# A fused AdaLN conditioning and top-2 mixture of experts: the flip of the next token group but one moved behind the second layer, with an earlier first gather

## The chip, the cores and the metric

The kernel runs on one core of a Trainium2 chip. A core has five engines that each work through a queue of instructions of their own, in the order in which the program wrote them: TensorE (PE in the rows: matmuls and transposes, PEld its weight loads), VectorE (DVE), ScalarE (ACT), GpSimd (POOL) and SyncE (SP, which here issues DMAs). Engines meet through semaphores only. The metric is the time of one execution on the device in microseconds.

## The reference

2048 tokens of width 256 are conditioned, a router picks two of eight experts for each, and the experts' sum is added to the input.

```python
def _ln(x, g, b): ...                       # layer norm over the last axis, scaled by g, shifted by b
h = _ln(x, pw_g[pathway_ids], pw_b[pathway_ids])
h = _ln(h, cp_g[compartment_ids], cp_b[compartment_ids])
t = _ln(x, tm_g[time_steps], tm_b[time_steps])
...                                          # m, n, r: x plus a row from a small MLP of a state; s: one more norm
cat = concatenate([w[0]*h, w[1]*t, w[2]*m, w[3]*n, w[4]*r, w[5]*s])
c = _ln(silu(cat @ int_W1 + int_b1) @ int_W2 + int_b2, int_g, int_be)

logits = c @ router_w.T + router_b           # 8 experts
topv, topi = top_k(logits, 2); gates = softmax(topv)
out = x + sum over e of gate_e * ((silu(c @ gate_w[e].T) * (c @ up_w[e].T)) @ down_w[e].T)   # F = 1024
```

## The kernel before, in words

**The front.** The tokens are worked in NG = 8 groups of GT = 2 tiles of 128 tokens. `groups` runs group 0 and 1, a loop on the engine for 2 to 5, then 6 and 7; each engine has its own function `group(g)`, and the order of its calls is the order of its queue. A group's way goes through all engines and is spread over several passes:

- VectorE takes the statistics of x (and of an older group's c), GpSimd makes `rstd` by a power (L441) and the shift (L447), and ScalarE writes the normalised x with `norm_x` (L672; in the opening VectorE has a `norm_x` of its own, L995).
- VectorE's `pathway` multiplies by the gathered pathway rows (L1008), adds (L1012) and takes statistics again (L1018 to L1027); GpSimd makes `rstd`, and ScalarE normalises that with `norm_h` (L664).
- TensorE turns the normalised x by four transposes (`flip_tokens`, L1424 through the helper `flip`) and the pathway part by four more (`flip_pathway`, the same line). ScalarE copies each out of its bank (`turned_x`, `turned_h`, both L678), and both transposes share one bank, so that one waits for the copy of the other.
- VectorE multiplies the copies by the gains (`gained`, L1038), ScalarE and GpSimd cut them into a high and a low half-precision part (`input_high` L749, `input_low` L507), and TensorE runs the first layer (L1455, L1459), with the gains (`gains_of`, L1417) and a part of x itself (`x_part`, L1447) beside it. ScalarE applies silu (L761), and TensorE runs the second layer (L1506, L1507).
- The result c is normalised by ScalarE (`norm_c`, L740), finished by GpSimd (`back_low` L521, `back_affine` L515, L517), written to DRAM, and turned for the router (`flip_c`, `route_logits` L1522).

**The early slots.** The experts work on slots of 128 gathered rows of one expert. The first four slots are chosen from early groups alone, so that they can start before the last group is routed: in group 6 VectorE counts and places them (L1141 to L1155) with TensorE's help (`count_early` L1539, `place_early` L1545), and `early_rows` (L1167) writes their row numbers. GpSimd gathers the rows by `gather_slot` (L526), TensorE turns them (`flip_rows`, L1532), VectorE copies them out (`rows_out`, L1162).

**The experts.** A slot takes gate and up (L1606), silu and product (L1205), and down (L1622). Expert weights arrive in pieces, cut by ScalarE (`split_high`, L730) and VectorE (`split_low`, L1077). The other slots are listed while the first ones run; `gate_rows` (L1317) on VectorE feeds matmuls that place the gates (L1662), in between matmuls of the early slots. The changed functions, word for word:

## Time and profile before

| what | value |
|---|---|
| median of 3 runs | 461.71 us (459.17 to 463.47) |
| the profiled execution | 462.41 us |
| its span | 460.0 us |
| mean granted clock of TensorE | 0.968 of full speed |
| busy in the span: TensorE | 408.2 us, 89% |
| VectorE | 276.4 us, 60% |
| GpSimd | 249.6 us, 54% |
| ScalarE | 215.6 us, 47% |

The span runs from the first to the last recorded instruction of the core, and times in the rows count from its start. Busy shares are averages over a front in which no engine is always busy and a long stretch of experts; which wait ends last in a stretch has to be read from that stretch.

### The profile page before, as it was taken

How to read it: one execution, taken by the hardware profiler on the slowest of the kernel's cores; microseconds unless marked ns; L12 is line 12 of the kernel's file. 1: busy time of each engine (PE TensorE's matmuls, PEld its weight loads, DVE VectorE, ACT ScalarE, POOL GpSimd, SP SyncE). 2: the span in 40 equal slices, each digit the busy share in tenths (PEclk: the TensorE clock that was granted, in tenths of full speed). 3: DMA queues.
4: the chain of work that ended last, by engine and by line, in shares of the span. 5: the costliest groups of instructions: out<-in, count | busy, mean ns of one | idle time of the engine just before them, and what ended most of it. 6: DMA issues, size and time to landing. Idle time of an engine off the chain costs nothing.

```text
span 460.0 us, 15024 instructions
## 1 busy us (share of the span) xinstructions
PE 408.2 (89%) x5132; PEld 376.2 (82%) x5132; DVE 276.4 (60%) x588; ACT 215.6 (47%) x375; POOL 249.6 (54%) x281
## 2 busy tenths in 40 slices
PE   0689699898868998999999999999999999999960
PEld 0457488677658998999999999999999999999950
DVE  2787787787847878655665566564665556433320
ACT  5714465656483532454454544545445455332320
POOL 4777687788675417767776776433323233242221
PEclk9999799999897999899999999999999999999995
DMA  8997161111123345547666566554544411111121
GB/s 275 328 383 264 61 239 48 46 46 58 57 68 93 97 117 165 148 124 180 152 170 153 148 152 160 131 128 117 97 115 111 91 13 20 18 11 23 11 23 12
DMA packets 24476, 53.50 MB, mean 116 GB/s; under 512 B 3622, under 2 KB 12198, under 8 KB 24140
## 3 DMA queue, kind: packets, MB, share of 16 engines
q1 hardware_dynamic: 15580, 36.92, 26.6%
q0 software_dynamic: 8432, 14.56, 15.8%
q10 hardware_dynamic: 432, 1.57, 0.9%
q8 instruction: 23, 0.38, 0.3%
q14 instruction: 9, 0.07, 0.1%
HBM read 46.35 MB, written 8.91 MB: 120 GB/s over the span
## 4 chain that ended last, share of the span: by engine, by line
PE 64%; DVE 12%; issue 8%; POOL 4%; ACT 4%; DMA 3%; SPq 1%; ACTq 0%; DVEq 0%; POOLq 0%
PE bank L1606 40%; PE bank L1622 19%; POOL rstd L441 2%; DMA w_lo<-in_gains 2%; PE bank L1532 2%; DVE area_n L1008 1%; ACT area_n L672 1%; DVE w_hi L1038 1%; DVE stats L1018 1%; PE bank L1662 1%; DVE w_lo L950 1%; DVE area_n L1012 1%; DMA out<-area_n,idx_end 1%; DVE w_lo L1077 1%; ACT w_hi L749 1%
## 5 line engine op out<-in xcount | busy, mean ns | idle before, releaser
L1606 PE MATMUL bank<-area_h,w_hi 128*128 128x128 f16 x2240 | 194.1, 220 | 1.7 <-DVE area_h L1162 1.3
L1606 PEld LDWEIGHTS bank<-area_h,w_hi 128*128 128x128 f16 x2240 | 153.4, 99 | 3.7 <-DVE area_h L1162 1.4
L1606 PE MATMUL bank<-area_h,w_lo 128*128 128x128 f16 x1120 | 155.1, 220 | 0.0
L828 ACT ACTIVATE area_h<-area_h 128x512 f16<-128x512 f32 x70 | 44.1, 630 | 131.4 <-DVE area_h L1205 117.4
L1622 PE MATMUL bank<-w_hi,area_h 128*128 128x256 f16 x560 | 103.0, 273 | 0.6 <-DVE area_h L1210 0.6
L1606 PEld LDWEIGHTS bank<-area_h,w_lo 128*128 128x128 f16 x1120 | 87.0, 99 | 0.0
L1077 DVE SCALAR_TENSOR_TENSOR w_lo<-staged,w_hi (+1 forms) x64 | 62.0, 1008 | 40.7 <-ACT w_hi L730 40.6
L1622 PE MATMUL bank<-w_lo,area_h 128*128 128x256 f16 x280 | 76.3, 273 | 0.0
L635 POOL DMA_INDIRECT out<-area_n,idx_now x33 | 58.7, 1778 | 28.9 <-POOL area_n L629 28.9
L1210 DVE TENSOR_TENSOR area_h<-area_h 128x512 f16<-128x512 f32 x70 | 49.1, 702 | 26.4 <-ACT area_h L828 26.4
L526 POOL DMA_INDIRECT area_x<-c_rows,gather_i x44 | 48.7, 1107 | 24.9 <-issue 23.8
L1622 PEld LDWEIGHTS bank<-w_hi,area_h 128*128 128x128 f16 x560 | 54.8, 98 | 6.5 <-DVE area_h L1210 0.9
L730 ACT ACTIVATE w_hi<-staged (+1 forms) x64 | 50.5, 835 | 16.6 <-issue 13.5
L1205 DVE SCALAR_TENSOR_TENSOR area_h<-bank,area_h 128x512 f32<-128x512 f32 x70 | 47.9, 685 | 10.0 <-PE bank L1606 9.0
L822 ACT ACTIVATE area_h<-bank 128x512 f32<-128x512 f32 x70 | 40.9, 584 | 15.7 <-PE bank L1606 15.0
L1162 DVE COPY area_h<-bank 128x512 f16<-128x512 f16 x36 | 15.2, 423 | 53.5 <-PE bank L1532 53.5
L627 POOL COPY idx_now<-scatter_i 128x1 int32 (+1 forms) x33 | 8.6, 260 | 60.5 <-DMA out<-area_n,idx_now 60.5
L629 POOL TENSOR_TENSOR area_n<-area_n,slot_gate 128x256 f32 (+1 forms) x33 | 22.0, 666 | 32.6 <-ACT area_n L836 32.3
L1455 PE MATMUL bank<-w_hi 128*128 128x256 f16 (+1 forms) x192 | 34.9, 285 | 2.0 <-POOL w_hi L507 2.0
L507 POOL TENSOR_TENSOR w_hi<-w_hi 128x512 f16<-128x512 f32 (+1 forms) x24 | 31.7, 1344 | 6.1 <-ACT w_hi L749 6.1
L1622 PEld LDWEIGHTS bank<-w_lo,area_h 128*128 128x128 f16 x280 | 27.4, 98 | 2.4
L441 POOL TENSOR_TENSOR rstd<-var_eps,neg_half 128x2 f32<-128x2 f32 (+1 forms) x19 | 16.5, 871 | 22.6 <-DVE neg_mean L987 12.4
(223 smaller groups left out, 530.6 us busy)
## 6 DMA issues: line engine op xcount, KB each, us to landing
staged<-in_moe_w SPq DMA_DIRECT2D x56, 384.0 KB
staged<-in_moe_w SPq DMA_DIRECT2D x2, 1536.0 KB, 15.2
c_rows<-w_lo SPq DMA_DIRECT2D x8, 256.0 KB, 2.2
area_h<-in_x SPq DMA_DIRECT2D x1, 1536.0 KB, 19.1
area_x<-in_x_cols SPq DMA_DIRECT2D x5, 256.0 KB, 2.8
w_lo<-in_int_w ACTq DMA_DIRECT2D x1, 768.0 KB, 6.8
w_hi<-in_mlp_w SPq DMA_DIRECT2D x1, 768.0 KB
area_x<-in_x_cols SPq DMA_DIRECT2D x1, 768.0 KB, 21.3
```

The costliest lines, as they stand in the source:

```text
L507: pool.tensor_tensor(in_lo[:, ds(g & 1, 1), cut].rearrange("p a k n -> p (a k) n"), inputs[:, cut], in_hi[:, ds(g & 1, 1), cut].rearrange( ...
L526: pool.indirect_dma_start(slot_x[:, s, :], None, table, bass.IndirectOffsetOnAxis(ap=gather_i[:, s:s + 1], axis=0))\
L635: pool.indirect_dma_start(out, bass.IndirectOffsetOnAxis(ap=idx_now[:], axis=0), y_now, None, compute_op=ALU.add).then_inc(scattered, 16)
L730: act.activation(w_hi[:, ds((q & (NBUF * NPC - 1)) * PW, PW)], staged[:, ds((q & (NPC - 1)) * PW, PW)], ACT.Copy, scale=W_SCALE).then_inc( ...
L822: act.activation(silu_g[:, h, :], ps_gate[h][:, :], ACT.Silu, scale=1.0 / W_SCALE).then_inc(silu_done, 1)
L828: act.activation(h_hi[:, h * HF:(h + 1) * HF, :], hidden[:, h, :].rearrange("p (c n) -> p c n", c=HF), ACT.Copy).then_inc(h_hi_done, 1)
L1077: v.scalar_tensor_tensor(w_lo[:, at], staged[:, ds((q & (NPC - 1)) * PW, PW)], W_SCALE, w_hi[:, at], ALU.mult, ALU.subtract).then_inc(lo_s ...
L1205: v.scalar_tensor_tensor(hidden[:, h, :], ps_up[h][:, :], H_SCALE / W_SCALE, silu_g[:, h, :], ALU.mult, ALU.mult).then_inc(hidden_done, 1)
L1210: v.tensor_tensor(h_lo[:, h * HF:(h + 1) * HF, :], hidden[:, h, :].rearrange("p (c n) -> p c n", c=HF), h_hi[:, h * HF:(h + 1) * HF, :], A ...
L1455: mm(ps_mid[f], w[:, n, k, f * P:(f + 1) * P], part, start=(n + k + i == 0 and not x_part_ahead(g)), stop=False)
L1606: last = mm(ps[:, f * P:(f + 1) * P], part[:, col:col + P], rows[:, xp * KC + k, :], start=(i == 0), stop=(i == 3 * KC - 1))
L1622: last = mm(y, hid[:, f, :], w[:, at:at + D], start=(f + i == 0), stop=(f == FC - 1 and i == 2))
```

## The change

Five things move; no computation is added or dropped.

- TensorE: `flip_tokens` of the next group but one stands behind `second_layer` of this one, where it stood at the head of the next pass. In the opening it stands ahead of `gains_of(2)`.
- ScalarE: `turned_x` of that group goes ahead of its `norm_h`, at the end of the pass, and no longer at the head of the next pass. Group 2's `norm_x` goes to VectorE, behind the second `gained` of group 1. In the last group `split_high(6)` moves ahead of `norm_c(6)`, `split_high(7)` ahead of `c_high(6)`.
- GpSimd: in the last group `gather_slot(0)`, with its two waits, comes first, ahead of the power and shift for c and of `back_low`.
- VectorE: in the last group two weight pieces are split ahead of the first `rows_out` and one behind it, where four were ahead; the fourth comes behind the ranking of group 6.
- VectorE: `gate_rows` is called ahead of `product(3, 0)`.

```diff
--- before.py
+++ after.py
@@ -530,6 +530,10 @@
             def group(g):
 
                 opening = isinstance(g, int) and g == 0
+                if not has(g + 1):
+                    pool.wait_ge(c_stored, 16 * (NE // GT))
+                    pool.wait_ge(early_gather, 1)
+                    gather_slot(0)
                 if not opening:
                     rstd_c_and_x(g - 1, g + 2, g * 2 + 5 if not isinstance(g, int) or g < NG - 1 else g * 2 + 4)
                 if opening:
@@ -538,10 +542,6 @@
                     gather_pw([14, 15])
                 if has(g - 2):
                     back_low(g - 2)
-                if not has(g + 1):
-                    pool.wait_ge(c_stored, 16 * (NE // GT))
-                    pool.wait_ge(early_gather, 1)
-                    gather_slot(0)
                 if has(g - 1):
                     back_affine(g - 1)
                 if not has(g + 1):
@@ -779,14 +779,14 @@
                     for k in range(KC):
                         silu(g, k)
                 else:
-                    if has(g + 1):
-                        turned_x(g + 1)
+                    if not has(g + 1):
+                        split_high(g - 1)
                     norm_c(g - 1)
                     silu(g, 0)
                 if has(g + 1):
                     turned_h(g + 1)
                     input_high(g + 1, 0, 2)
-                    if has(g + 2):
+                    if has(g + 2) and not opening:
                         norm_x(g + 2)
                 else:
                     spread_iota(1)
@@ -795,20 +795,23 @@
                     flip_c(g - 1)
                 if has(g + 1):
                     input_high(g + 1, 2, 3)
+                if not has(g + 1):
+                    split_high(g)
                 if not opening:
                     c_high(g - 1)
                 if isinstance(g, int) and g == 1:
                     act.wait_ge(stage_ready, NPC)
                     act.wait_ge(hot_ready, 2)
-                if not opening:
+                if not opening and has(g + 1):
                     split_high(g - 1)
                 if has(g + 2):
+                    turned_x(g + 2)
                     norm_h(g + 2)
                 elif has(g + 1):
                     act.wait_ge(h_step, NG * 6 - 4)
                     spread_iota(0)
                 else:
-                    for q in (g, NPC, NPC + 1):
+                    for q in (NPC, NPC + 1):
                         split_high(q)
 
             input_high(0, 0, 2)
@@ -1177,6 +1180,8 @@
                 if has(g + 1):
                     gained(g + 1, 0)
                     gained(g + 1, 1)
+                if opening:
+                    norm_x(2)
                 if has(g + 1) and not has(g + 2):
                     early_places()
                 if has(g - 2):
@@ -1190,9 +1195,10 @@
                 if has(g + 1) and not has(g + 2):
                     early_rows()
                 if not has(g + 1):
-                    for q in (g - 1, g, NPC, NPC + 1):
+                    for q in (g - 1, g):
                         split_low(q)
                     rows_out(0, x_first)
+                    split_low(NPC)
 
             groups(dve, group)
             variance_x_c(NG + 1, NG - 1)
@@ -1331,6 +1337,7 @@
             dve.wait_ge(consts_ready, 1)
             take_logits(NG - 2)
             rank(NG - 2)
+            split_low(NPC + 1)
             constants()
             product(0, 0, first=True)
             low_part(0, 0)
@@ -1358,9 +1365,9 @@
             low_part(2, 1)
             slot_experts()
             piece_table()
+            gate_rows()
             product(3, 0)
             low_part(3, 0)
-            gate_rows()
             split_low(NPC + 3)
             rows_out(4)
             product(3, 1)
@@ -1547,8 +1554,6 @@
 
             def group(g):
                 opening = isinstance(g, int) and g == 0
-                if has(g + 1) and not opening:
-                    flip_tokens(g + 1)
                 if opening:
                     opening_layer()
                 else:
@@ -1570,6 +1575,8 @@
                     pe.wait_ge(mid_ready, NG * KC)
                     flip_rows(0, early=True)
                 second_layer(g)
+                if has(g + 2):
+                    flip_tokens(g + 2)
                 if ahead:
                     x_part(g + 1, 1)
                 if opening:
```

TensorE, end of a pass of the loop of groups 2 to 5, before: second layer (L1506, L1507), part of x (L1447), logits (L1522), and then, behind the branch, the transposes of x for the next pass (L1424).

```order
L1506 MATMUL bank<-w_lo 128x256 x2
L1507 MATMUL bank<-w_lo,area_n 128x256
L1447 MATMUL bank<-area_x,w_lo 128x256 [waits x_tr_ready,mid_ready]
L1447 MATMUL bank<-area_x,w_lo 128x256
L1522 MATMUL bank<-router_g,w_hi 128x8 [waits router_ready,cflip_out]
L1522 MATMUL bank<-router_g,w_hi 128x8 x3
L337 UNCONDITIONAL_BRANCH
L337 ISA
L1424 MATMUL bank<-ident,area_n 128x128 [waits hturn_ready,xn_ready]
L1424 MATMUL bank<-ident,area_n 128x128 x3
```

The same place in the changed kernel, where the lines stand 7 further down (L1431 are the transposes, L1513 and L1514 the second layer, L1454 the part of x).

```order
L1513 MATMUL bank<-w_lo 128x256
L1514 MATMUL bank<-w_lo,area_n 128x256
L1513 MATMUL bank<-w_lo 128x256 x2
L1514 MATMUL bank<-w_lo,area_n 128x256
L1431 MATMUL bank<-ident,area_n 128x128 [waits hturn_ready,xn_ready]
L1431 MATMUL bank<-ident,area_n 128x128 x3
L1454 MATMUL bank<-area_x,w_lo 128x256 [waits x_tr_ready,mid_ready]
L1454 MATMUL bank<-area_x,w_lo 128x256
L1529 MATMUL bank<-router_g,w_hi 128x8 [waits router_ready,cflip_out]
L1529 MATMUL bank<-router_g,w_hi 128x8 x3
```

The four transposes, and their wait for the normalised x, have moved from behind the loop's branch to behind the second layer.

ScalarE, end of the loop and begin of group 6, before: the split of a weight piece (L730), `norm_h` (L664), the branch, `turned_x` (L678), `norm_c` (L740).

```order
L730 ACTIVATE w_hi<-staged 128x768
L664 ACTIVATE area_n<-area_n,shift,rstd 128x256 [waits hshift_ready]
L664 ACTIVATE area_n<-area_n,shift,rstd 128x256
L337 REGISTER_ALU
L337 COMPARE_AND_BRANCH
L678 ACTIVATE area_n<-bank 128x512 [waits xflip_done,h_step]
L740 ACTIVATE area_n<-bank,shift,rstd 128x256 [waits cflip_done,c_scaled,xc_shift_ready]
L740 ACTIVATE area_n<-bank,shift,rstd 128x256
```

The same in the changed kernel.

```order
L730 ACTIVATE w_hi<-staged 128x768
L681 ISA
L678 ACTIVATE area_n<-bank 128x512 [waits xflip_done,h_step]
L664 ACTIVATE area_n<-area_n,shift,rstd 128x256 [waits hshift_ready]
L664 ACTIVATE area_n<-area_n,shift,rstd 128x256
L337 REGISTER_ALU
L337 COMPARE_AND_BRANCH
L740 ACTIVATE area_n<-bank,shift,rstd 128x256 [waits cflip_done,c_scaled,xc_shift_ready]
L740 ACTIVATE area_n<-bank,shift,rstd 128x256
```

The copy L678 now stands ahead of the two instructions of `norm_h`, and `norm_c` is the first of the next pass.

GpSimd, from group 6's low parts (L507) into the last group, before; L526 is the gather of the first slot.

```order
L507 TENSOR_TENSOR w_hi<-w_hi 128x512 [waits in_hi_ready] x3
L441 TENSOR_TENSOR rstd<-var_eps,neg_half 128x2 [waits xc_var_ready]
L447 TENSOR_TENSOR shift<-neg_mean,rstd 128x2 [waits rstd_ready]
L521 TENSOR_TENSOR w_lo<-w_lo 128x2x256 [waits c_hi_ready]
L526 DMA area_x<-c_rows,gather_i 128x512 [waits early_gather,c_stored]
L515 TENSOR_TENSOR w_lo<-area_n,rows_sb 128x512 [waits c_lo_ready,c_hi_ready,cn_ready]
L517 TENSOR_TENSOR w_lo<-w_lo,rows_sb 128x512 [waits c_scaled]
```

The same in the changed kernel.

```order
L507 TENSOR_TENSOR w_hi<-w_hi 128x512 [waits in_hi_ready] x3
L526 DMA area_x<-c_rows,gather_i 128x512 [waits early_gather,c_stored]
L441 TENSOR_TENSOR rstd<-var_eps,neg_half 128x2 [waits xc_var_ready]
L447 TENSOR_TENSOR shift<-neg_mean,rstd 128x2 [waits rstd_ready]
L521 TENSOR_TENSOR w_lo<-w_lo 128x2x256 [waits c_hi_ready]
L515 TENSOR_TENSOR w_lo<-area_n,rows_sb 128x512 [waits c_lo_ready,c_hi_ready,cn_ready]
L517 TENSOR_TENSOR w_lo<-w_lo,rows_sb 128x512 [waits c_scaled]
```

The gather, with its waits for the row numbers and the stored rows, has moved ahead of power, shift and `back_low`.

## Rows read from the trace of the kernel before

**Rows 1.** TensorE's list of waits; columns: waiter <- releaser: total us, times, longest.

```profile
PE bank L1424 <- ACT area_n L678: 8.1, 5, 4.3
```

**Rows 2.** ScalarE timeline, loop pass of group 5; columns: start us, us, engine, line.

```profile
104.02 0.57 ACT L678 ACTIVATE area_n<-bank 128x512 f32<-128x512 f32 x1
105.84 1.02 ACT L740 ACTIVATE area_n<-bank,shift,rstd 128x256 f32<-128x256 f32 x2 [1.25 <-POOL shift L447]
```

**Rows 3.** VectorE timeline, the same pass.

```profile
101.77 0.16 DVE L1027 TENSOR_SCALAR neg_mean<-mean_var 128x2 f32<-128x2 f32 x1
...
104.82 1.28 DVE L1038 TENSOR_TENSOR w_hi<-area_n,bank 128x512 f32<-128x512 f32 x2 [0.43 <-ACT area_n L678]
...
109.95 1.42 DVE L1008 TENSOR_TENSOR area_n<-area_n,area_x 128x512 f32<-128x512 f32 x1 [1.51 <-ACT area_n L672]
...
114.68 0.16 DVE L1027 TENSOR_SCALAR neg_mean<-mean_var 128x2 f32<-128x2 f32 x1
```

**Rows 4.** GpSimd timeline, the same pass.

```profile
104.39 1.01 POOL L441 TENSOR_TENSOR rstd<-var_eps,neg_half 128x4 f32<-128x4 f32 x1 [1.40 <-DVE neg_mean L987]
...
109.67 4.28 POOL L507 TENSOR_TENSOR w_hi<-w_hi 128x512 f32 x3
```

**Rows 5.** VectorE timeline, the opening groups.

```profile
31.70 0.76 DVE L995 TENSOR_SCALAR area_n<-area_h,mean_var,rstd 128x256 f32<-128x256 f32 x2
...
41.26 1.29 DVE L1038 TENSOR_TENSOR w_hi<-area_n,bank 128x512 f32<-128x512 f32 x2
...
44.88 3.62 DVE L1008 TENSOR_TENSOR area_n<-area_n,area_x 128x512 f32<-128x512 f32 x1 [1.23 <-ACT area_n L672]
48.54 0.69 DVE L1012 TENSOR_TENSOR area_n<-area_n,area_x 128x512 f32<-128x512 f32 x1
```

**Rows 6.** GpSimd timeline, the opening.

```profile
44.56 3.38 POOL L507 TENSOR_TENSOR w_hi<-w_hi 128x512 f16<-128x512 f32 x3
```

**Rows 7.** TensorE timeline, end of the last group and the first expert matmul.

```profile
136.88 0.58 PE L1532 MATMUL bank<-ident,area_x 128*128 128x128 f16 x4 [3.33 <-DMA area_x<-c_rows,gather_i]
...
142.92 0.40 PE L1606 MATMUL bank<-area_h,w_hi 128*128 128x128 f16 x4 [1.30 <-DVE area_h L1162]
```

**Rows 8.** GpSimd timeline, the last group.

```profile
130.09 1.43 POOL L441 TENSOR_TENSOR rstd<-var_eps,neg_half 128x2 f32<-128x2 f32 x1 [1.50 <-DVE neg_mean L987]
...
133.08 1.04 POOL L526 DMA_INDIRECT area_x<-c_rows,gather_i  x1 [0.17 <-POOL w_lo L521]
```

**Rows 9.** ScalarE timeline, the last two groups.

```profile
127.77 0.83 ACT L730 ACTIVATE w_hi<-staged 128x768 f16<-128x768 f32 x1
...
131.83 1.02 ACT L740 ACTIVATE area_n<-bank,shift,rstd 128x256 f32<-128x256 f32 x2 [1.43 <-POOL shift L447]
...
134.90 0.48 ACT L761 ACTIVATE w_lo<-bank,cols 128x256 f32<-128x256 f32 x1
```

**Rows 10.** VectorE timeline, the last two groups.

```profile
117.59 1.28 DVE L1038 TENSOR_TENSOR w_hi<-area_n,bank 128x512 f32<-128x512 f32 x2 [0.97 <-issue]
...
128.53 0.15 DVE L1167 TENSOR_SCALAR gather_i<-bank 128x4 int32<-128x4 f32 x1
...
137.84 4.68 DVE L1077 SCALAR_TENSOR_TENSOR w_lo<-staged,w_hi 128x768 f16<-128x768 f32 x4 [5.94 <-ACT w_hi L730]
```

**Rows 11.** Busy time by stretch: length, PE, PEld, DVE, ACT, POOL (instructions), clock, DMA.

```profile
100.90:113.80 12.90, 11.06 (x85) 9.34 (x84) 10.27 (x33) 7.98 (x15) 10.13 (x11) 1.00 0.17 52
143.00:147.00 4.00, 4.00 (x44) 4.00 (x45) 2.17 (x21) 1.51 (x3) 1.17 (x3) 0.57 0.50 151
190.00:260.00 70.00, 70.00 (x1060) 67.68 (x1058) 41.12 (x61) 33.75 (x58) 50.58 (x50) 1.00 0.63 156
```

**Rows 12.** Timeline of all engines around the gate matmuls.

```profile
176.93 0.68 DVE L1205 SCALAR_TENSOR_TENSOR area_h<-bank,area_h 128x512 f32<-128x512 f32 x1
...
178.91 1.62 DVE L1317 TENSOR_TENSOR w_hi<-w_hi,vals 128x2816 f16<-128x2816 f16 x1
...
180.59 1.18 PE L1662 MATMUL bank<-w_hi 128*128 128x88 f16 x6 [1.33 <-DVE w_hi L1317]
```

## The prediction

> **What bounds the kernel now.** I read the list of TensorE's waits first, then the busy time by stretch, then the timelines of one pass of the group loop and of the last two groups. The profiled execution took 462.41 us around a span of 460.0; the median of the three runs shown is 461.71, 0.7 lower, and they lie between 459.17 and 463.47. From the first expert matmul at 142.92 on [rows 7] the kernel is TensorE's: in the sample stretch of 70 us it is busy for 70.00 at the full 2.4 GHz [rows 11]. So what is won before that point, or in the short ramp behind it, reaches the end undiminished; in between lies only the wait of 1.33 us for the gates [rows 12]. Ahead of it TensorE's largest sum of waits that the change touches is 8.1 us, five waits of the transposes L1424 for the ScalarE copy L678 [rows 1]; then comes one of 3.33 for the first gathered slot [rows 7].
>
> The 8.1 us look like the prize, and mostly are not. The longest of the five took 4.3, the others (8.1 - 4.3) / 4 = 0.95 each. A pass of the loop (here the one of group 5) takes 12.91 us, and a closed chain of other engines accounts for all of it. From the start of `norm_c` at 105.84 [rows 2] ScalarE works through to `norm_x`, L672, on which VectorE's pathway multiplication waits until 109.95 [rows 3]: 4.11 us. The pathway's last statistics are written by 114.68 + 0.16 = 114.84 [rows 3]: 4.89. In the pass before, that same instruction ended at 101.93 and GpSimd's power for the next x and c began at 104.39 [rows 3, 4]: 2.46. Power, shift and hand-over to `norm_c` at 105.84 take 1.45 [rows 2, 4]. 4.11 + 4.89 + 2.46 + 1.45 = 12.91, which is also the distance from 101.77 to 114.68 [rows 3]. `turned_x` at 104.02 is done by 104.59, and ScalarE then still waits 1.25 for GpSimd's shift before `norm_c` [rows 2]: the copy is not in that chain.
>
> **The change, part by part.**
>
> *Flip behind the second layer, copy ahead of `norm_h`.* Nothing is added: four transposes and one 0.57 us copy [rows 2] change place. The copy now falls into the gap in which ScalarE waits for `shift` of the pathway, and needs the mul of that pathway, done by about 111.4 [rows 3]. TensorE can start the pathway flip once `norm_h` is done, some 0.6 us sooner, and VectorE `gained`, which waited 0.43 [rows 3]. But both then wait longer at the next place, for the chain above: `turned_h` still stands behind `norm_c` [rows 2]. In the loop I take 0. The bounds: VectorE's mul took 1.42 us because a GpSimd subtraction had just begun at 109.67 [rows 3, 4], against 0.69 for the same shape undisturbed [rows 5], so `gained` and `split_low` 0.43 earlier can move that collision either way. Avoiding it gives 0.7 a pass, four passes 2.8; meeting one more costs as much, 2.8.
>
> *`norm_x(2)` on VectorE in the opening.* Now: the pair of `gained` ends at 42.55, the pathway mul waits for `norm_x` on ScalarE until 44.88, and then takes 3.62 us, until GpSimd's three subtractions (44.56 to 47.94) are over; the add follows at 48.54 [rows 5, 6]. Then: `norm_x` takes 0.76 as the row of group 1 shows, from 42.66 to 43.4, the third `gained` (half of the pair's 1.29) to 44.1, the mul runs from 44.2 to 44.9, the subtractions begin behind it, and the add meets them. If it is held to their end as the mul was, they end some 0.3 later (48.25) and the add by 48.85 instead of 49.23: 0.4 us won. If it gets in after the first, as the mul of the loop did [rows 3, 4], it ends by 46.6, and GpSimd, busy with its subtractions until 48.9, gives `norm_h` about 2.0 earlier. I take 0.4, from the row at the same place, and keep 2.0 for the range. The Trainium skill (SBUF — State Buffer, "Who interferes with whom") says that a VectorE operation with two SBUF inputs and a GpSimd operation that reads SBUF exclude each other, and that whichever issues first holds the port for its whole instruction. By that rule the add would queue behind the first subtraction only, and this term would be 2.0, the total 453.0; the 3.62 us row, where three in a row went first, speaks against the simple form.
>
> *Group 6.* The first two `gained` of group 7 waited 0.97 us [rows 10]; the row names no releaser, but their input is `turned_x(7)`, then made behind `norm_h(7)`. On them `count_early` and the whole early-slot chain on VectorE hang. That copy is now made a pass earlier: 1.0 us. Lock-outs by GpSimd in that chain may keep some of it or give as much again: 0 to 2.
>
> *`gather_slot(0)` ahead of the normalisation.* Its indices are there at 128.53 + 0.15 [rows 10], but it is issued at 133.08, behind power, shift and `back_low` [rows 8], and lands for TensorE at 136.88 after a wait of 3.33 [rows 7], 3.8 after issue. Issued at 128.7 it lands by 132.5. Its 1.04 us end at 129.8, before the power at 130.09 could start (VectorE's signal came then), so nothing behind it on GpSimd, `back_low` and `back_affine` included, is delayed; if the indices came late, the cost would be at most its 1.04. The wait does not go whole: `flip_rows(0)` also needs the last silu of group 7, which ends at 134.90 + 0.48 = 135.38 [rows 9]. So 136.88 - 135.43 = 1.45.
>
> *Splits of the expert's weights spread out.* Today four `split_low` run from 137.84 to 142.52 ahead of the copy of the slot's rows, and TensorE waits 1.30 for it [rows 7, 10]. With `split_high(6)` ahead of `norm_c`, `split_high(7)` ahead of `c_high` and only two splits before the copy, VectorE is done about 2 us before TensorE, which from its flip at 136.88 to the wait that began at 142.92 - 1.30 had 4.74 us of work [rows 7]. The 1.30 go. `split_high(6)`, 0.83 us by its row, fits in the 1.43 that ScalarE idles before `norm_c(6)` [rows 9]; without that cover it would delay it by 0.8.
>
> *The clock.* The first expert matmuls, behind the wait of 1.30, ran near 1.2 GHz: 143 to 147 shows a granted 0.57 [rows 11], which lost 4.0 x 0.43 = 1.7 us of full-rate work. With no wait ahead of them this should go: 1.7. Bounds: 0, if the shorter wait of about 2 us that stays ahead of the second layer brings a drop that reaches so far, and 3.4, if a second stretch of the size goes with the 3.33.
>
> *`gate_rows` ahead of `product(3,0)`.* TensorE's 1.33 us wait goes: `gate_rows` (1.62 from 178.91) moves to where `product(3,0)` stood, 176.93, and is done at 178.6, before TensorE comes to it at 180.59 - 1.33 = 179.26 [rows 12]. The product, now later by 1.6, is wanted only by the slot behind the gate matmuls. Bound: 0 if the gates' other input, ScalarE's, is not there yet at 176.9.
>
> Sum: 0.4 + 0 + 1.0 + 1.45 + 1.30 + 1.7 + 1.33 = 7.2 us; 462.41 - 7.2 = 455.2, and the median is 0.7 below the profiled run: I predict **454.5 us**.
>
> **Rivals.** (a) *The loop shortens too.* The five waits for the copy are real, and the collisions between VectorE and GpSimd may shift in its favour: 1.6 more in the opening, 2.8 in the loop, 454.5 - 4.4 = 450.1. For it: four passes alike, so one shift repeats. Against it: the chain that adds up to 12.91 without the copy. (b) *The hand-over gives half.* The clock stays low into the experts (1.7 back), the early-slot chain gains nothing (1.0), and `split_high(6)` loses its cover (0.8): 454.5 + 3.5 = 458.0, no difference that counts. For it: a wait of about 2 us is left before `flip_rows`. (c) *Slower, by the clock in the loop.* TensorE idles 12.90 - 11.06 = 1.84 us in a pass [rows 11], now in pieces; behind the change most of it is one wait for `gained`, as long as the 1.30 that preceded the drop at 143. A drop makes TensorE's work of a pass longer, and the 1.84 take the first part. With 10 us of each pass at 1.2 GHz (5.0 lost) four passes lose 4 x 3.16 = 12.6: 467. It decides from 1.84 + 7.2 / 4 = 3.6 us lost a pass; the pass, all at full speed now [rows 11], speaks against it. (d) *The move does nothing in the loop*: that is my forecast's own term of 0, and costs nothing more.
>
> **How the numbers follow.** The forecast with its own range of 452 to 457: 0.51. (a) 0.25. (b) 0.20. (c) 0.04. A measurement of this kernel tells about 1%, 4.6 us, from no change, so below 457.1 is faster: the forecast and (a), 0.76. Within 1%: (b), 0.20. Slower: 0.04. The range goes from 449 (most of (a)) to 459 (past (b)).
>
> **What would show it.** Right: TensorE's wait for the copy L678 is gone from its list while the pass still takes 12.6 to 13.0 us, with a longer wait for `gained` (L1417); the first gather is issued before the power of group 6; `flip_rows(0)` starts when the last silu ends; the first expert matmul stands at about 138 to 140 with no wait ahead and a full clock behind; no wait before the gate matmuls. Wrong: a pass below 12.3 us (rival (a)), low clock in the loop (c), or a first expert matmul past 141.

## The result and the profile after

The changed kernel takes 457.52 us in the median of 20 runs (455.02 to 461.62), the kernel before 461.86 (20 runs, 459.17 to 464.43). The ratio is 0.9923 with an interval of 0.9893 to 0.9952: 3.6 us faster in the mean, between 2.2 and 4.9; the medians lie 4.3 apart. The ratios here and below leave out executions more than 1.5% above the fastest of the same kernel, which takes away four of the twelve of e1_again and none elsewhere. The forecast was 454.5, a gain of 7.2. So the sign held and the whole range, 449 to 459; the forecast's own range, 452 to 457, was missed by 0.5, and half of the gain did not come. The profiled execution of the changed kernel is one of its longer ones, 461.34 us with a span of 459.4, and has to be read with that in mind. Lines up to 800 stand as before, VectorE's 3 to 6 and TensorE's 7 further down.

TensorE's list of waits, changed kernel (us in total, times, longest):

```profile
PE bank L1431 <- ACT area_n L664: 7.0, 5, 3.7
...
PE bank L1424 <- DVE w_hi L1041: 3.6, 4, 1.0
...
PE bank L1539 <- ACT w_lo L761: 1.9, 1, 1.9
```

The wait for the copy of [rows 1] has not gone, it has another name: 7.0 us in five waits for `norm_h` (L664), which is now the last input of the transposes, beside four of up to 1.0 for `gained`, 3.6 in all. In the kernel before, the waits for `gained` were 2.4:

```profile
PE bank L1417 <- DVE w_hi L1038: 2.4, 3, 0.8
```

The wait for the gathered rows is down from 3.33 [rows 7] to 1.9, and what ends it is the last silu (L761), as forecast. The waits for the slot's copy and for the gate rows [rows 7, 12] are not in the list any more.

TensorE's timeline at the hand-over, changed kernel:

```profile
135.11 0.61 PE L1539 MATMUL bank<-ident,area_x 128*128 128x128 f16 x4 [1.87 <-ACT w_lo L761]
...
141.02 0.59 PE L1613 MATMUL bank<-area_h,w_hi 128*128 128x128 f16 x4
```

And at the gates:

```profile
178.69 5.39 PE L1669 MATMUL bank<-w_hi 128*128 128x88 f16 x32
```

The first flip of gathered rows stands at 135.11 against 136.88, the first expert matmul at 141.02 against 142.92 and has no wait in front, nor have the gate matmuls. GpSimd issues the first gather ahead of its power, by its timeline:

```profile
129.14 1.04 POOL L526 DMA_INDIRECT area_x<-c_rows,gather_i  x1 [0.89 <-DVE gather_i L1170]
130.20 0.99 POOL L441 TENSOR_TENSOR rstd<-var_eps,neg_half 128x2 f32<-128x2 f32 x1
```

VectorE has copied the slot's rows out 3.4 us before TensorE asks for them, by its own:

```profile
137.18 0.42 DVE L1165 COPY area_h<-bank 128x512 f16<-128x512 f16 x1
```

From 137.18 + 0.42 = 137.60 on the slot could have begun, as far as VectorE goes. TensorE came at 141.02, since it worked at half its clock. Busy time by stretch, changed kernel (columns as in [rows 11], the clock is the third from the right):

```profile
135.00:138.00 3.00, 2.89 (x11) 2.26 (x12) 1.70 (x3) 3.00 (x6) 2.53 (x3) 0.50 0.47 163
138.00:141.00 3.00, 3.00 (x13) 2.54 (x12) 1.52 (x6) 0.25 (x1) 2.20 (x3) 0.50 0.33 93
141.00:144.00 3.00, 3.00 (x30) 3.00 (x31) 2.35 (x18) 0.23 (x1) 0.92 (x2) 0.50 0.61 184
165.00:169.00 4.00, 4.00 (x41) 3.69 (x39) 2.36 (x5) 0.82 (x2) 0.15 (x1) 0.90 0.36 100
```

What takes TensorE 3.06 us at full clock (an experiment below shows it) took 141.02 - 135.11 = 5.91 here. In the kernel before it took 4.74 [rows 7], at a granted clock of 0.66 from 136.88 to 141.62.

The front gained nothing. ScalarE's `norm_c` for groups 0, 1, 2 and 6, changed kernel:

```profile
53.73 1.02 ACT L740 ACTIVATE area_n<-bank,shift,rstd 128x256 f32<-128x256 f32 x2 [1.47 <-POOL shift L447]
...
66.31 1.02 ACT L740 ACTIVATE area_n<-bank,shift,rstd 128x256 f32<-128x256 f32 x2 [1.34 <-POOL shift L447]
...
79.68 1.02 ACT L740 ACTIVATE area_n<-bank,shift,rstd 128x256 f32<-128x256 f32 x2 [1.79 <-POOL shift L447]
...
131.50 1.02 ACT L740 ACTIVATE area_n<-bank,shift,rstd 128x256 f32<-128x256 f32 x2 [0.71 <-POOL shift L447]
```

From the first to the last of these are 77.77 us. The first pass of the loop, from 66.31 to 79.68, takes 13.37.

### The profile page after: what moved, and what is told of

Same layout as the page of the kernel before. It is cut to its first block, busy times and chain, and to the rows that moved or that the text cites. A ratio compares the mean times of both kernels' runs of the same rounds, so it can differ in the third digit from the quotient of the medians.

```text
span 459.4 us, 15032 instructions
## 1 busy us (share of the span) xinstructions
PE 411.3 (90%) x5132; PEld 378.0 (82%) x5132; DVE 280.2 (61%) x590; ACT 215.3 (47%) x373; POOL 245.6 (53%) x281
## 4 chain that ended last, share of the span: by engine, by line
PE 67%; DVE 11%; issue 7%; POOL 4%; ACT 4%; DMA 3%; SPq 1%; DVEq 0%; ACTq 0%; POOLq 0%
PE bank L1613 42%; PE bank L1629 20%; POOL rstd L441 2%; DMA w_lo<-in_gains 2%; PE bank L1539 2%; DVE w_hi L1041 2%; DVE area_n L1011 2%; ACT area_n L672 1%; DVE stats L1021 1%; PE bank L1669 1%; DVE w_lo L953 1%; DVE area_n L1015 1%; DMA out<-area_n,idx_end 1%; ACT area_n L678 1%; PE bank L1513 1%
## 5 line engine op out<-in xcount | busy, mean ns | idle before, releaser
L1613 PE MATMUL bank<-area_h,w_hi 128*128 128x128 f16 x2240 | 196.3, 222 | 0.6 <-issue 0.6
L1613 PEld LDWEIGHTS bank<-area_h,w_hi 128*128 128x128 f16 x2240 | 155.1, 100 | 2.5 <-issue 0.9
L635 POOL DMA_INDIRECT out<-area_n,idx_now x33 | 56.5, 1713 | 28.9 <-POOL area_n L629 28.9
L526 POOL DMA_INDIRECT area_x<-c_rows,gather_i x44 | 46.1, 1047 | 25.4 <-issue 23.1
L730 ACT ACTIVATE w_hi<-staged (+1 forms) x64 | 50.8, 837 | 16.7 <-issue 14.8
L1462 PE MATMUL bank<-w_hi 128*128 128x256 f16 (+1 forms) x192 | 33.7, 278 | 2.7 <-POOL w_hi L507 2.7
L507 POOL TENSOR_TENSOR w_hi<-w_hi 128x512 f16<-128x512 f32 (+1 forms) x24 | 31.8, 1348 | 5.9 <-ACT w_hi L749 5.9
L1462 PE MATMUL bank<-w_hi,w_lo 128*128 128x256 f16 (+1 forms) x96 | 26.6, 277 | 0.0
```

What stands on the lines that cost most here:

```text
L507: pool.tensor_tensor(in_lo[:, ds(g & 1, 1), cut].rearrange("p a k n -> p (a k) n"), inputs[:, cut], in_hi[:, ds(g & 1, 1), cut].rearrange( ...
L526: pool.indirect_dma_start(slot_x[:, s, :], None, table, bass.IndirectOffsetOnAxis(ap=gather_i[:, s:s + 1], axis=0))\
L635: pool.indirect_dma_start(out, bass.IndirectOffsetOnAxis(ap=idx_now[:], axis=0), y_now, None, compute_op=ALU.add).then_inc(scattered, 16)
L730: act.activation(w_hi[:, ds((q & (NBUF * NPC - 1)) * PW, PW)], staged[:, ds((q & (NPC - 1)) * PW, PW)], ACT.Copy, scale=W_SCALE).then_inc( ...
L1462: mm(ps_mid[f], w[:, n, k, f * P:(f + 1) * P], part, start=(n + k + i == 0 and not x_part_ahead(g)), stop=False)
L1613: last = mm(ps[:, f * P:(f + 1) * P], part[:, col:col + P], rows[:, xp * KC + k, :], start=(i == 0), stop=(i == 3 * KC - 1))
```

## The experiments

Each kernel was timed against the kernel before on the same chip; the ratio to it stands with its interval. Three of the thirteen are the kernel before with a part of the change, three more build on the late parts of it, the others on the changed kernel.

**The changed kernel again (e1_again).** No edit.

> The changed kernel once more, unchanged. Theory 1 (the clock took the rest back): the waits ahead of the first gathered slot, the experts and the gates went as forecast, 1.45 + 1.30 + 1.33 = 4.1 us, but stretches of low granted clock around the hand-over and the gates fall differently in each execution. Then this profile loses clock at other places than the first one (there 134 to 144.5, 168 to 172, 181.5 to 189), by at least 1 us more or less, and the times again lie in two bunches, 455 to 458 and 460 to 462. Theory 2 (the front took it back: passes of the loop 0.1 to 0.4 us longer, lock-outs in the early-slot chain): the profile loses clock in the same places, within 0.5 us of the first sum.

Ratio 0.991 (0.9872 to 0.9948), 12 runs from 454.69 to 462.1; by the mean of all twelve it is 0.9943. Busy time by stretch in this profile:

```profile
138.00:141.00 3.00, 3.00 (x39) 2.79 (x38) 2.14 (x9) 0.32 (x1) 2.49 (x4) 1.00 0.35 96
...
165.00:169.00 4.00, 4.00 (x36) 3.61 (x35) 1.49 (x5) 1.63 (x3) 2.46 (x3) 0.57 0.42 133
```

The same program has full clock from 138 to 144 here, where the first profile had half, and half from 165 to 169, where that had 0.90. The first expert matmul came at 139.60 instead of 141.02, with flips at the same place (135.18 and 135.11). Over the 32 executions of this program the mean granted clock tells the time nearly alone: in 14 it was 0.963 or less, and they took 460.1 to 462.1 us; in the other 18 it was 0.968 or more, and they took 454.7 to 459.3. That bears out theory 1 as far as the clock goes: where it falls differs from execution to execution. The two bunches of times are less clean than I had written.

**The late parts alone (e4_tail_only).** The kernel before with the edits in the last group and at the gates; flip, copy and group 2's normalisation stay.

```diff
-                pool.wait_ge(c_stored, ...); pool.wait_ge(early_gather, 1); gather_slot(0)   # behind back_low
+                pool.wait_ge(c_stored, ...); pool.wait_ge(early_gather, 1); gather_slot(0)   # first in the last group
 ...                                    # split_high, split_low and gate_rows as in the change
```

> The kernel before with the late parts of the change alone: the early gather, the spread weight splits and the earlier gate rows; the flip, its copy and group 2's normalisation stay where they were. Theory 1: these parts bring nearly all that the change brings: within 1 us of the changed kernel, about 4 below the kernel before. Theory 2: the moved flip costs 1 us or more net, so this kernel is 1 to 2 us faster than the changed one. The forecast's own terms (1.4 us for opening and group 6) would make it 1.4 slower than the changed one.

Ratio 0.9912 (0.9876 to 0.9947), median 456.97 of 12: as fast as the whole change, and the forecast's extra 1.4 us of the front do not show. The medians, 0.55 apart, speak for theory 1; the times alone do not exclude theory 2, but the rows give the moved flip a cost of 0.37 and not of 1 us. Its `norm_c` for groups 0 and 6:

```profile
53.86 1.02 ACT L740 ACTIVATE area_n<-bank,shift,rstd 128x256 f32<-128x256 f32 x2 [0.98 <-POOL shift L447]
...
131.26 1.02 ACT L740 ACTIVATE area_n<-bank,shift,rstd 128x256 f32<-128x256 f32 x2 [0.72 <-POOL shift L447]
```

77.40 us from first to last, 0.37 less than with the moved flip, of which the first pass of the loop has 0.39 (66.42 to 79.40, 12.98).

**The front alone (e5_flip_only).** The kernel before with the moved flip, its copy, and `norm_x(2)` on VectorE.

```diff
-                if has(g + 1) and not opening:
-                    flip_tokens(g + 1)
 ...
                 second_layer(g)
+                if has(g + 2):
+                    flip_tokens(g + 2)
 ...
+                    turned_x(g + 2)
                     norm_h(g + 2)
```

> The kernel before with the front part of the change alone: the moved flip and its copy, and group 2's normalisation on VectorE. The forecast's terms for it: 0.4 + 0 + 1.0 = 1.4 us faster. Theory from the rows of the changed kernel and of the late parts alone (norm_c of group 6, counted from TensorE's first matmul: 120.4 with the moved flip, 120.2 without): the first pass of the loop takes 13.37 and not 12.99, the others 0.05 to 0.07 longer, the early-slot chain 0.8 longer between the second gained and the row numbers; norm_c of group 6 at 120.3 to 120.5 from that matmul and the time within 1 us of the kernel before.

Ratio 1.0001 (0.9978 to 1.0023): nothing, within 1 us. The forecast's 1.4 is outside. The passes take 13.37, 12.99 and 12.98 as in the changed kernel, and `norm_c` of group 6 stands 120.05 us behind TensorE's first matmul, a little under the 120.3 to 120.5 that I had written.

**The gate rows alone (e6_gates_only).** The kernel before with one line moved.

```diff
             piece_table()
+            gate_rows()
             product(3, 0)
             low_part(3, 0)
-            gate_rows()
```

> The kernel before with the gate rows ahead of the product alone. Forecast: TensorE's wait of 1.33 us before the gate matmuls is gone and the time falls by 1.3. Rival: the clock behind the gate matmuls takes it: the wait gone in the rows, the time within 0.7 of the kernel before.

Ratio 0.9967 (0.9942 to 0.9992), 1.5 us with an interval of 0.4 to 2.7. The gate matmuls start at 179.26 with no wait in front. In the mean this agrees with the forecast's 1.33. The rival is not out of it: the four runs with a mean granted clock of 0.961 or 0.962 took 461.86 to 462.57, where 26 executions of the kernel before at 0.961 to 0.963 took 462.40 in the mean.

**TensorE kept busy (e3_warm).** Twelve matmuls that nobody reads, in the two waits ahead of the second layer.

```diff
+                if not has(g + 1):
+                    keep_warm(5)
                 if has(g - 1):
                     flip_c(g - 1)
+                if not has(g + 1):
+                    keep_warm(7)
```

> The changed kernel with twelve matmuls that nobody reads (512 columns each) on TensorE in the last group, five ahead of the turning of c (where it waits 1.26 us) and seven ahead of the first flip of gathered rows (1.87). No wait is removed. Theory 1: the granted clock stays full from 132 to 144 and the first expert matmul comes at about 139.9 instead of 141.0, with full rate behind it: about 2.5 us below the changed kernel (455 in the median). Theory 2: the clock there doesn't set the time: within 1 us of the changed kernel.

Ratio 0.9915 (0.9885 to 0.9945), median 457.59 of 10. The mean, 457.53, is 1.1 us below that of all 32 executions of the changed kernel (458.64), with an interval from 2.4 below to 0.1 above: the 2.5 of theory 1 are not shown, nor that it gains nothing. The clock did what was expected, by the stretches:

```profile
135.00:138.00 3.00, 3.00 (x22) 2.60 (x23) 1.80 (x3) 3.00 (x5) 2.52 (x3) 1.00 0.45 158
138.00:141.00 3.00, 3.00 (x55) 3.00 (x55) 2.66 (x10) 0.75 (x2) 2.50 (x3) 1.00 0.31 87
```

TensorE's timeline at the hand-over:

```profile
135.00 0.40 PE L1539 MATMUL bank<-ident,area_x 128*128 128x128 f16 x4 [0.36 <-ACT w_lo L761]
...
138.06 0.38 PE L1617 MATMUL bank<-area_h,w_hi 128*128 128x128 f16 x4
```

Full clock, and 3.06 us from the flip to the first expert matmul at 138.06. But the lead of 1.5 us over e1_again (139.60) is 0.5 by the matmuls that list the slots' tokens (161.19 against 161.70): TensorE waits 0.51 us for the last `norm_c` and more for what the trace does not name. So the clock at the hand-over is real, and in this profile two thirds of the lead it gave were gone 23 us later.

**The next waits taken away (e2_iota_late, e7_tail_next_waits, e8_full_next_waits).** The second iota spreading goes behind the weight splits (e2, on the changed kernel); then also two gathers behind the power for the last c, on the late parts (e7) and on the changed kernel (e8).

```diff
-                else:
-                    spread_iota(1)
 ...
                     for q in (NPC, NPC + 1):
                         split_high(q)
+                    spread_iota(1)
 ...                                              # e7 and e8 only:
-                    for s in range(1, ES):
-                        gather_slot(s)
+                    gather_slot(1)
 ...
             rstd_c_and_x(NG - 1, NG + 1, NG * 2 + 3)
+            for s in range(2, ES):
+                gather_slot(s)
```

> The changed kernel with the second spreading of the iota on ScalarE (1.91 us, ahead of the last silu of group 7, for which the first flip of gathered rows now waits 1.87) moved behind the last weight split, where ScalarE idles for 5.5 us. Theory 1: the silu and the flip come 1.7 us sooner, the wait ahead of the flip falls under 0.4, TensorE idles less ahead of the second layer and so keeps more of its clock: 1.7 to 5 us below the changed kernel, 453 to 456 in the median. Theory 2: exactly the 1.7 and no more, with the same lost clock.

> The late parts of the change alone, and the two waits that came up next taken away: the second iota spreading behind the weight splits, so that the last silu and the first flip of gathered rows come 1.0 to 1.7 us sooner, and the third and fourth gather on GpSimd behind the power for the last c, so that TensorE's wait of 2.5 us for the last norm_c, which the late iota alone had, falls under 1. Theory 1 (these waits, and the clock that falls behind them, set the time): first expert matmul at 137.5 or sooner, gate matmuls at 173 or sooner, 2 us or more below the late parts alone: 453 to 455. Rival (the waits only change place again): within 1 us of the late parts alone.

> The changed kernel with the same two further edits. Theory 1: 2 us or more below the changed kernel, and above the same edits without the moved flip by the 0.25 us that the moved flip costs, too little to tell. Rival (the moved flip's 1.4 us of forecast come out once the waits behind it are gone): 1 us or more below the version without it.

Ratios 0.9896 (0.9847 to 0.9946, 6 runs), 0.9939 (0.9911 to 0.9966) and 0.9905 (0.9879 to 0.993, 6 runs). The flip lost its wait in all three, and TensorE then waited further on. None shows the gain that was expected of it: e2's median of 456.68 is 0.8 below the changed kernel's, not 1.7 or more. Its timeline in e2:

```profile
144.25 0.66 PE L1430 MATMUL bank<-ident,area_n 128*128 128x128 f32 x4 [2.54 <-ACT area_n L740]
```

And in e7:

```profile
142.02 0.65 PE L1430 MATMUL bank<-ident,area_n 128*128 128x128 f32 x4 [1.89 <-ACT area_n L741]
...
146.15 0.40 PE L1612 MATMUL bank<-area_h,w_hi 128*128 128x128 f16 x4 [1.01 <-DVE area_h L1166]
```

In e2 the first expert matmul is 3.5 us earlier than in the changed kernel's first profile, and 2.54 us are given back waiting for the last `norm_c`. In e7 it is at 135.93, the earliest of all, and 1.89 + 1.01 + 0.54 us go to `norm_c`, the second slot's copy and VectorE's choice of experts. The gate matmuls, expected at 173, come at 176.11. The rival holds for e7: the waits change place. e8's 457.46 against e7's 457.92 and the changed kernel's 457.52 tells nothing apart.

**A different order of the first slots (e9_tail_order, e10_full_order).** On e7 and e8, the second up layer of the first slot and ScalarE's silu for it go ahead of the last c, and with them the turning of the second slot's rows.

```diff
-            flip_c(NG - 1)
             flip_rows(1, early=True)
             up_layer(1, 0, x_first)
-            route_logits(NG - 1)
-            slot_gate_up(1, 0, 0)
+            flip_c(NG - 1)
+            ...                                   # the same two waits as in slot_gate_up
+            gate_layer(0, 0, x_t)
+            route_logits(NG - 1)
+            up_layer(0, 0, x_t)
```

> The late parts with the two next waits taken away, as before, and the wait that took their place (1.9 us of TensorE for norm_c of the last group) filled: the first slot's second up layer goes ahead of the turning of the last c, and ScalarE's silu for it ahead of the copy. If TensorE's waits behind the early start are all that kept it from the end: 2 us below that version, 455.5 to 456.5. Rival (VectorE's routing work sets the gate rows whatever TensorE does): the wait is gone, other waits of VectorE's results take its place, and the time stays within 1 us.

> The same on top of the changed kernel, with the moved flip. Same two answers; and since the moved flip costs 0.36 us in the rows and gains nothing, within 1 us of the version without it.

Ratios 1.001 (0.9994 to 1.0025) and 0.9988 (0.997 to 1.0006): slower than e7 and e8 by 3 us and more, which neither answer had. In e9 the wait for `norm_c` is down to 0.33, and a longer one came in behind it, for the second slot's copy on VectorE:

```profile
146.49 0.61 PE L1612 MATMUL bank<-area_h,w_hi 128*128 128x128 f16 x4 [3.47 <-DVE area_h L1166]
```

Behind it TensorE works slowly as well: its granted clock from 147 to 161 is 0.71 in e9 and in e10, where e7 has 1.00. The two differ by 1.4 us in the median, a little over the expected 1.

**GpSimd out of the way (e11_small_gpsimd).** Three operations of group 6 work on 8 of 256 columns. This leaves out most of c for two groups, so the kernel does less work, and it is read for the front alone.

```diff
-                pool.tensor_tensor(c, cn, int_g[:, None, :]...
+                n = 8 if isinstance(g, int) and g == NG - 3 else D
+                pool.tensor_tensor(c[:, :, 0:n], cn[:, :, 0:n], int_g[:, None, 0:n]...
 ...                                              # the same for the addition and for the low part of group 4
```

> The changed kernel with three GpSimd operations of group 6 cut to 8 of 256 columns (the low part of group 4's c, scale and shift of group 5's c): this leaves out part of c for two groups, so only the front's rows are read. Theory (VectorE's small operations in the early-slot chain stretch from 0.17 to 1.0 us because GpSimd's operations hold them up): from the end of the second gained of group 7 to the start of the early rows' write the chain falls from 10.5 us to 9 or less, and the first stretched operations vanish. Rival (VectorE waits there for TensorE or its own results): 10.5 as before, within 0.3.

VectorE's timeline of the early-slot chain, changed kernel:

```profile
116.41 1.28 DVE L1041 TENSOR_TENSOR w_hi<-area_n,bank 128x512 f32<-128x512 f32 x2
117.60 1.00 DVE L1144 TENSOR_SCALAR area_h<-early_mine 128x8 f32<-128x8 f16 x1
...
121.08 1.08 DVE L1154 CAST early_row<-early_i 128x16 f16<-128x16 int32 x1
122.19 1.10 DVE L1155 TENSOR_TENSOR area_h<-iota,early_row 128x32 f16<-128x32 f32 x1
...
128.18 0.15 DVE L1170 TENSOR_SCALAR gather_i<-bank 128x4 int32<-128x4 f32 x1
```

The same in e11:

```profile
116.25 1.28 DVE L1045 TENSOR_TENSOR w_hi<-area_n,bank 128x512 f32<-128x512 f32 x2
117.44 0.17 DVE L1148 TENSOR_SCALAR area_h<-early_mine 128x8 f32<-128x8 f16 x1
...
119.14 0.17 DVE L1158 CAST early_row<-early_i 128x16 f16<-128x16 int32 x1
119.35 0.19 DVE L1159 TENSOR_TENSOR area_h<-iota,early_row 128x32 f16<-128x32 f32 x1
...
125.38 0.16 DVE L1174 TENSOR_SCALAR gather_i<-bank 128x4 int32<-128x4 f32 x1
```

GpSimd in the same stretch, changed kernel:

```profile
117.42 1.16 POOL L521 TENSOR_TENSOR w_lo<-w_lo 128x512 f16<-128x512 f32 x1
118.75 1.09 POOL L515 TENSOR_TENSOR w_lo<-area_n,rows_sb 128x512 f32<-128x512 f32 x1 [0.17 <-POOL w_lo L521]
```

Operations on 8 to 32 columns take 1.00, 1.08 and 1.10 us beside GpSimd's long ones, and 0.17 to 0.19 without; two more between them (0.69 and 1.01) behave alike. From the end of the two `gained` (start + 1.28) to the row numbers the chain takes 10.49 us in the changed kernel, 9.66 before [rows 10], and 7.85 here. `norm_c` of group 6 comes 11.44 us behind that of group 5, where it was 14.00, and the two runs took 453.83 and 455.17. The theory holds: these are collisions. That the chain alone sets the front's end is not shown, since the small operations also shorten GpSimd's own queue; the next experiment takes the two apart.

**GpSimd in another order (e12_full_gpsimd_late, e13_tail_gpsimd_late).** Nothing is left out; in group 6 two low parts of the input go first.

```diff
+                late = isinstance(g, int) and g == NG - 2
+                if late:
+                    input_low(g + 1, 0)
+                    input_low(g + 1, 1)
                 if has(g - 2):
                     back_low(g - 2)
 ...
-                    for n in range(3):
+                    for n in range(2 if late else 0, 3):
```

> The changed kernel, in group 6 with GpSimd's two low parts of group 7's input ahead of the low part, scale and shift of c, not behind them; nothing is left out. The five operations still meet VectorE's early-slot chain, but for its first 2.5 us GpSimd has nothing to do. If the collisions set that chain: from the second gained's end to the row numbers 9.5 us or less where the changed kernel took 10.5, norm_c of group 6 as much sooner, the time 1 us lower or more. Rival (a collision only changes place): 10 to 10.5 and the same time.

> The same order on GpSimd with the late parts of the change alone (chain 9.5 us there). If the collisions set that chain: 8.5 or less, the time 1 us below the late parts alone, so about 456. Rival: as before within 0.3 us of chain.

With the moved flip the chain falls to 7.86 us (117.32 + 1.28 to 126.46), as short as with the small operations; without it it takes 10.08, longer than the 9.66 of the late parts alone. So the order decides, by where single operations meet. VectorE's timeline in e12:

```profile
117.32 1.28 DVE L1045 TENSOR_TENSOR w_hi<-area_n,bank 128x512 f32<-128x512 f32 x2
...
126.46 0.16 DVE L1174 TENSOR_SCALAR gather_i<-bank 128x4 int32<-128x4 f32 x1 [0.34 <-PE bank L1556]
```

GpSimd's, behind it:

```profile
129.59 1.03 POOL L526 DMA_INDIRECT area_x<-c_rows,gather_i  x1 [0.16 <-issue]
130.65 0.74 POOL L441 TENSOR_TENSOR rstd<-var_eps,neg_half 128x2 f32<-128x2 f32 x1
```

The row numbers are there at 126.6, but the gather is issued at 129.59 and the power starts at 130.65, behind the third low part: of the 2.6 us only 0.26 reach `norm_c` of group 6 (13.74 us after that of group 5, where the changed kernel takes 14.00). Ratios 0.9885 (0.9853 to 0.9917, 6 runs) and 0.9909 (0.9879 to 0.9939). e12 has the lowest ratio of the versions that compute everything, but its interval meets the changed kernel's, and its six executions all had a mean granted clock of 0.972 or more, at which the changed kernel's fourteen took 456.27 in the mean, e12's 456.87. The gain of 1 us that was expected is not shown. The front's end thus hangs on GpSimd's queue too, and not on VectorE's chain alone.

Where the kernels stand, by profile (starts in us of the first matmul of each kind):

| kernel | first expert matmul | matmuls listing tokens | gate matmuls |
|---|---|---|---|
| before | 142.92 | 166.65 | 180.59 |
| changed, first and second profile | 141.02, 139.60 | 164.67, 161.70 | 178.69, 175.77 |
| e4_tail_only | 139.58 | 161.68 | 174.05 |
| e3_warm | 138.06 | 161.19 | 173.58 |
| e2_iota_late | 137.51 | 164.00 | 176.40 |
| e7_tail_next_waits | 135.93 | 162.08 | 176.11 |

With a first expert matmul at 135.9 the tokens are listed no earlier than with one at 139.6, and TensorE's very first matmul, from which all follows, stood 0.9 us earlier in that profile (10.20 against 11.10, e4's). So with `norm_c` of group 6 where it is in these kernels, 130.7 to 132.3, a start of the experts ahead of about 139 does not bring the tokens sooner by as much. In e11, whose `norm_c` of group 6 stands at 128.78, the experts start at 137.11 and the tokens are listed at 159.20.

## Why the prediction was half right

**Held.** The waits that were to go in the last group and at the gates went, each by its own term. The wait for the flip ends with the last silu (1.77 us sooner, of which 1.45 were forecast and the rest is where the two profiles start). The gather went out 0.8 us behind its row numbers (128.33 to 129.14), not at once, so it ended at 130.18 and the power began 0.5 behind its input; that this cost nothing is owed to the power, which took 0.99 where it had 1.43 [rows 8]. The slot's copy is no longer waited for (1.30), the gate rows neither (1.33 forecast, 1.5 alone). 1.45 + 1.30 + 1.33 = 4.08, less the 0.37 by which the front became longer, is 3.7; measured are 3.6. That the two agree so closely is in part luck. Beside executions of the kernel before at the same mean granted clock (96 were timed along with the experiments), the 32 of the changed kernel gain 1.3 us at 0.961 to 0.963 (461.15 in 14 against 462.40 in 26) and 3.7 us at 0.971 to 0.977 (456.33 in 13 against 460.03 in 14): by these means the removed waits come out whole only in executions whose clock stays up. That the copy L678 is not in the loop's chain held too. What took the place of its wait held only in part: the wait for `gained` grew from 2.4 to 3.6, but the larger part, 7.0, is the wait for `norm_h`, which the prediction did not name.

**Failed: the front, 1.4 us.** Alone it is worth nothing (e5_flip_only). The opening's 0.4: the forecast had the mul done ahead of GpSimd's subtractions. It started 0.44 us ahead of them and was held to their end all the same. VectorE's timeline in the changed kernel's opening:

```profile
43.38 4.38 DVE L1011 TENSOR_TENSOR area_n<-area_n,area_x 128x512 f32<-128x512 f32 x1
47.79 0.69 DVE L1015 TENSOR_TENSOR area_n<-area_n,area_x 128x512 f32<-128x512 f32 x1
```

GpSimd's, in the same stretch:

```profile
42.84 0.95 POOL L435 DMA_INDIRECT area_x<-in_pw_table,pw_idx  x1 [0.30 <-issue]
43.82 3.38 POOL L507 TENSOR_TENSOR w_hi<-w_hi 128x512 f16<-128x512 f32 x3
```

It ran 4.38 us, not the 0.7 that the term had for it: while GpSimd was issuing a gather (42.84 to 43.79) and through the three subtractions right behind. The add began at 47.79 against 48.54 [rows 5], and the pair of `gained` ahead of it had begun 0.77 us sooner (40.49 against 41.26): nothing is won. The Trainium skill (SBUF — State Buffer, "Who interferes with whom") has the two engines exclude each other, which this row bears out, with 4.38 us; that VectorE waits for one operation of GpSimd's only, from which the prediction had worked out 2.0 us and a total of 453.0 (by its own terms 452.9), it does not.

The loop's 0 is a loss of 0.56 in the four passes against e4_tail_only, most of it in the first, 13.37 against 12.98. VectorE's weight split came ahead of GpSimd's low part there, which then took 1.97 us, not 1.16, and the next collision fell on a small copy inside the pathway's statistics. GpSimd's timeline in that pass of the changed kernel:

```profile
66.08 1.97 POOL L521 TENSOR_TENSOR w_lo<-w_lo 128x512 f16<-128x512 f32 x1
```

VectorE's:

```profile
73.88 0.97 DVE L1067 COPY top_v<-sorted_v 128x4 f32 x1
```

And the same copy in e4_tail_only:

```profile
74.38 0.18 DVE L1068 COPY top_v<-sorted_v 128x4 f32 x1
```

0.97 against 0.18. I had the collisions as a bound of both signs and took the middle.

Group 6's 1.0 is 0.2. The copy did come earlier, the two `gained` start at 116.41 against 117.59 [rows 10], and the chain behind them became 0.83 us longer, with five stretched operations ahead of L1157 where the kernel before had three. This step had been given "0 to 2" for exactly that reason; e11_small_gpsimd shows the reason, and e12_full_gpsimd_late that another order on GpSimd shortens the chain by more than that, of which 0.26 reach the front's end.

**Failed: the clock, 1.7 us.** The term assumed that without a wait ahead of the experts the second low stretch would go. The wait of 1.87 ahead of the second layer stayed, the clock is half from there on in both profiles of the changed kernel, and in the first it stays so until past 141, into the experts, where the term had won its time. The first expert matmul at 141.02 is past 141, which the prediction had named as a sign of being wrong; in the second profile it came at 139.60, with a full clock behind. Worse, the sum took the clock's 1.7 and the splits' 1.30 as two gains that add. In the kernel before VectorE's splits ended last, so part of TensorE's slow second layer lay beside them and cost nothing; with the splits gone that slowness is on the path (137.60 against 141.02). The prediction took the 4.74 us from the flip to the wait as TensorE's work, which takes 3.06 at full clock. So of the 1.77 and 1.30 that the two waits gave, 5.91 - 4.74 = 1.17 went again, and the first expert matmul came 1.90 sooner. And where the clock was kept up (e3_warm) the expected 2.5 did not come on the end.

**Failed: that what is won ahead of the experts reaches the end undiminished.** From the first gate matmul to the end of the span took 279.4 us in the kernel before, 280.7 and 281.4 in the two profiles of the changed kernel, and 278.1 in e4_tail_only. The granted clock from 175 to 192 was 0.90, 0.80, 0.80 and 1.00 there, so a low stretch at the gates takes back or gives as much as one of the smaller terms, and the sum had none for it.

**The rivals.** (b), which had the clock stay low into the experts and the early-slot chain gain nothing, comes nearest to what happened, 458.0 by its sum and 457.52 measured. Its clock stayed low in the first profile only, and its early-slot chain gained 0.2. Its third part, `split_high(6)` without cover, did not: `norm_c(6)` still waits 0.71 us for GpSimd's shift behind it. I gave it 0.20. (a) and (c) did not come: no pass of the loop is below 12.9 us, from one pathway's last statistics (L1030) to the next, or at a low clock.

## What to carry to other kernels

A wait that is removed ahead of an engine with two clocks is worth its length only if the work behind it runs at the same clock afterwards; ask first whether another engine's end was covering a slow stretch, and do not add the wait and the clock as two gains. Price a chain of many small VectorE operations with its collisions against GpSimd, not by its own durations: moving the chain by one microsecond changes which of them meet, and another order of GpSimd's queue was worth more to it (2.6 us) than the earlier input. Then ask which other queue sets the end of the stretch, as only 0.26 of those 2.6 reached it. Before a start is made earlier still, look for the point behind which nothing waits for it any more.

## What the runs showed that was not expected

- VectorE operations on 8 to 32 columns took 1.0 to 1.1 us, not 0.17, beside GpSimd operations of 1.1 us, and the reverse happens too: GpSimd's low part took 1.97 us, not 1.16, beside a VectorE split.
- Three GpSimd operations without a gap held one VectorE operation for 4.38 us though it had started 0.44 us before the first of them, during the issue of a gather. In the passes of the loop the same three took 4.28 instead of 3.38, and VectorE got in after the first [rows 3, 4, 6].
- The low clock comes behind slow matmuls too: in the second profile of the changed kernel it is 0.57 from 165 to 169, behind the matmuls that list tokens, where TensorE had no wait.
